# Decoder layer on one core: the gate over the row sum is multiplied into the softmax probabilities by VectorE, and the attention output is only copied from PSUM

## The chip, the cores and the metric

The kernel runs on one core of a Trainium2 chip. The core has five engines that run side by side, each with a queue of its own that it works through in order: TensorE (PE in the profile, its weight loads as PEld), VectorE (DVE), ScalarE (ACT), GpSimd (POOL) and SyncE (SP, which here only starts transfers). They meet through semaphores. The metric is the device time of one execution in microseconds (us); lower is better.

## The reference: what is computed

The layer takes 8 batches of 256 tokens of width 128, all in float32, and adds three parts to the tokens, each on a layer norm of what came before: gated causal attention with 16 heads of width 64, a retention over a context, and a mixture of 12 experts of which each token uses 3. The change lies in the attention:

```
x    = rmsnorm(layernorm(tokens)) * norm_w
q, k, v = x @ Wq, split(x @ Wkv)              # 16 heads of width 64
sim  = (q @ k^T) * 64**-0.5, masked above the diagonal
attn = softmax(sim)                           # exp(sim - rowmax) / rowsum
out  = attn @ v
out  = sigmoid(x @ Wg) * out                  # one gate per token and head
tokens + concat_heads(out) @ Wout
```

Division by the row sum and the gate are both one number per token (row of `attn`) and head. They may be multiplied into the row of `attn` before the product with V, or into the row of `out` behind it.

## The kernel before: how the work is tiled and ordered

The tokens of a batch are two tiles of 128 rows (`T = 2`). The 16 heads are taken two at a time, in 8 pairs (`PAIRS`), and a pair is one **step**, s = 0 to 7. Since the mask is causal, a pair and head has only three blocks of 128 x 128 probabilities (`BLOCKS = 3`): tile 0 of the rows against tile 0 of the columns, and tile 1 of the rows against both. They lie side by side in `p_sb[:, s % 2, h, :]`, 384 columns, rows of tokens on the partitions.

The stages of one pair s are spread over three steps, and each engine has the stages of different pairs in one step:

- TensorE in step s: `scores(s)` (L694: the mask as a small matmul, then q k^T into PSUM), `qk_of(s+1)` (L674: the projections of the next pair), `turn(s-1)` (L714: the blocks of probabilities are transposed, since the product with V wants columns on the partitions), `weigh(s-2)` (L729: the product with V, into the PSUM bank `ob`).
- VectorE in step s: `ratio(s-1)` (L1015: the reciprocal of the row sums, times the gates), `maxima(s)` (L1005: row maxima of the scores), further work of other stages, `scale_out(s-2)` (L1025: the product with V, turned, from PSUM into `oT`), further work.
- ScalarE in step s: `qk_out(s+1)` (L531), `probs(s)` (L535: four exponentials with their row sums), `pT_out(s-1)` (L544: the transposed blocks from PSUM to `pT`).

The product with V comes out turned: the tokens are its columns, the 64 values of a head its partitions. A factor per token is therefore one per column there, and the kernel before needs it in that form: `ratio` writes the factor, repeated over 64 columns for each head, as a 128 x 256 tile `rg`; `turn` transposes its two 128 x 128 blocks behind the probabilities (L726), into the fourth block of the PSUM banks `tb`; `pT_out` copies all four blocks; and `scale_out` multiplies the product by that block.

Around this, in the same queues, run the other parts of the layer for the batch before and the one before that. In steps 2 to 7 of a batch they are, for the batch before: `project` (L772, PE, step 2), `first_residual` (L1051, DVE, step 3), the retention's `state` and `read_state` (L789 and L1059, steps 4 and 5), `deviation` (L1046, DVE, steps 4 and 7), `second_residual` (L1072, step 6), `route_a` (L1086, step 7). In steps 0 and 1 the routing of tokens to experts for the batch before that: `choose` (L1097), `route_b` (L1106), `route_c` (L1119). `values` (L756, PE, step 1) computes V of the present batch and waits for `route_b` (`v_filled`), because they share a PSUM bank. GpSimd does the elementwise work of the retention (L399 to L441) and sends the rows to the experts (L456). The order of each queue is written out by hand and does not change at run time. When all 8 batches are through, the experts' matmuls follow, 36 tiles of 256 rows.

The semaphores of the change: `turn` waits in the kernel before for `a_P` (the exponentials of the pair are done) and `a_PT` (ScalarE has emptied the banks `tb`), transposes the six blocks of probabilities, then waits for `v_rg` and transposes the two blocks of `rg`. `maxima` gives `v_nm`, for which `probs` waits; `scale_out` gives `v_norm`, for which the next `weigh` waits, as it uses the same PSUM bank.

Of the kernel before, what the change touches and what calls it, by code (L numbers as in the profile page):

```python
# [11 lines left out]
ALU = mybir.AluOpType  # L12
ACT = mybir.ActivationFunctionType
AX = mybir.AxisListType

P = 128
B, S, D = 8, 256, 128
T = S // P
NT = B * T
H, DH = 16, 64  # L20
PAIRS = H // 2
BLOCKS = 3
# [50 lines left out]
def bc(ap, dim, n):  # L73

    shape = list(ap.shape)
    return ap.unsqueeze(dim).broadcast_to(shape[:dim] + [n] + shape[dim:])


def decoder(nc, x, ctx, norm_w, wq, wkv, wout, wg, f_wg, f_wup, f_bup, f_wdown, f_bdown, tables, out):
    with ExitStack() as stack:  # L80
        def sb(name, shape, dt=F32):
            return stack.enter_context(nc.sbuf_tensor(name, shape, dt))
# [4 lines left out]
        def sem(name):  # L87
            return stack.enter_context(nc.semaphore(name))
# [23 lines left out]
        ident = sb("ident", [P, P])  # L112
# [14 lines left out]
        gate = sb("gate", [P, T, H])  # L127
        v_sb = sb("v_sb", [P, T, H, DH])
        nmx = sb("nmx", [P, 2, 2, 2])
        p_sb = sb("p_sb", [P, 2, 2, BLOCKS * P])  # L130
        pT = sb("pT", [P, 2, 2, (BLOCKS + 1) * P])
        total = sb("total", [P, 2, T, 2])
        rr = sb("rr", [P, T, 2])
        rg = sb("rg", [P, 2, T, P])
        oT = sb("oT", [P, PAIRS, T, P])
        x1b = sb("x1b", [P, T, D])
        x2b = sb("x2b", [P, T, D])
# [82 lines left out]
        tb = [bank("tb_a"), bank("tb_b")]  # L220
        ob = bank("ob")
# [11 lines left out]
        def score_place(w, h):  # L233
# [15 lines left out]
        pe_S, pe_T, pe_PV, pe_Z, pe_XT, pe_G, pe_V, pe_OUT, pe_RET, pe_XN, pe_LG = (  # L249
            sem(n) for n in ("pe_S", "pe_T", "pe_PV", "pe_Z", "pe_XT", "pe_G", "pe_V", "pe_OUT",  # L250
                             "pe_RET", "pe_XN", "pe_LG"))
        v_nm, v_split, v_xlo, v_rg, v_norm, v_V, v_x1, v_x2, v_xn2, v_ret, v_xc3, v_xn3, v_lg, v_dl, v_xrn, v_chain = (
            sem(n) for n in ("v_nm", "v_split", "v_xlo", "v_rg", "v_norm", "v_V", "v_x1", "v_x2", "v_xn2", "v_ret", "v_xc3", "v_xn3",
                             "v_lg", "v_dl", "v_xrn", "v_chain"))
        a_P, a_PA, a_qk, a_hi_wv, a_PT, a_V, a_xT, a_xN, a_ge, a_xn3T, a_el = (
            sem(n) for n in ("a_P", "a_PA", "a_qk", "a_hi_wv", "a_PT", "a_V", "a_xT", "a_xN", "a_ge", "a_xn3T", "a_el"))
# [10 lines left out]
        def at(b, per, k):  # L267


            if isinstance(b, tuple):  # L270
                return b[0] * per + (b[1] * per + k)
            return b * per + k

        def wait(eng, s, value):
            if not isinstance(value, int) or value > 0:
                eng.wait_ge(s, value)
# [229 lines left out]
        def _(act):  # L506
# [37 lines left out]

            def pT_out(b, s):
                act.wait_ge(pe_T, at(b, PAIRS, s + 1))
                wait(act, v_norm, at(b, PAIRS, s - 1))
                for h in range(2):
                    ins = act.activation(pT[:, s % 2, h, :], tb[h][:, :], ACT.Copy)  # L549
                ins.then_inc(a_PT, 1)  # L550

            def v_out(b, n, src, t, half):
# [105 lines left out]
        def _(pe):  # L658
# [53 lines left out]
                ins.then_inc(pe_S, 1)  # L712

            def turn(b, s):  # L714
                pe.wait_ge(a_P, at(b, PAIRS, s + 1))

                wait(pe, a_PT, at(b, PAIRS, s))
                if s == 1:
                    pe.wait_ge(v_V, at(b, 2, 2))
                    pe.wait_ge(a_V, at(b, 2, 2))  # L720
                for h in range(2):
                    for k in range(BLOCKS):
                        pe.transpose(tb[h][:, k * P:(k + 1) * P], p_sb[:, s % 2, h, k * P:(k + 1) * P], ident[:, :])
                pe.wait_ge(v_rg, at(b, PAIRS, s + 1))
                for t in range(T):
                    ins = pe.transpose(tb[t][:, BLOCKS * P:], rg[:, s % 2, t, :], ident[:, :])  # L726
                ins.then_inc(pe_T, 1)

            def weigh(b, s):  # L729
# [204 lines left out]
        def _(dve):  # L934
# [42 lines left out]
            link1(first_moments(0, T))  # L977
            first_scale(0, T)

            CHAIN = 50  # L980
            sent = [0]

            def chain(i=None):


                def link(ins, carry=False):
# [3 lines left out]
                    ins.then_inc(v_chain, 1)  # L990
                    dve.wait_ge(v_chain, sent[0] if i is None else i * CHAIN + sent[0])
                    if carry:
# [22 lines left out]
            def ratio(b, s, link):  # L1015
                if s == 0:
                    dve.wait_ge(a_ge, at(b, 1, 1))
                    link(dve.tensor_scalar(gate1[:, :, :], gexp[:, :, :], 1.0, None, ALU.add))
                    link(dve.reciprocal(gate[:, :, :], gate1[:, :, :]))
                dve.wait_ge(a_P, at(b, PAIRS, s + 1))  # L1020
                link(dve.reciprocal(rr[:, :, :], total[:, s % 2, :, :]))
                dve.tensor_tensor(rg[:, s % 2, :, :].rearrange("p t (h d) -> p t h d", h=2), bc(rr[:, :, :], 3, DH),  # L1022
                                  bc(gate[:, :, 2 * s:2 * s + 2], 3, DH), ALU.mult).then_inc(v_rg, 1)

            def scale_out(b, s):  # L1025
                dve.wait_ge(pe_PV, at(b, PAIRS, s + 1))
                dve.tensor_tensor(oT[:, s, :, :], ob[:, 0:S].rearrange("p (t i) -> p t i", t=T),  # L1027
                                  pT[:, s % 2, :, BLOCKS * P:], ALU.mult).then_inc(v_norm, 1)

            def v_out(b, n, src, t, half):  # L1030
                dve.wait_ge(pe_V, at(b, 4, n))
# [103 lines left out]
            def step(cur, prev, nxt, older, s, link):  # L1135
# [16 lines left out]
                        deviation(link, brs3)  # L1152
                        route_a(prev, link)
                if (cur is not None or prev is not None) and (w := lagged(cur, prev, s, 2)) and (cur is not None or s < 2):
                    scale_out(*w)
                if cur is not None and s == 1:
                    v_out(cur, 2, zb, 1, 1)
                    v_out(cur, 3, tb[0], 0, 1)
# [155 lines left out]
```

## Time and profile before

Three executions took 597.10, 598.89 and 598.86 us, median 598.86. The profiled execution took 598.44 us; its span, from the first to the last instruction, is 596.7 us, so 1.7 us lie around the span.

| engine | busy us | share of the span | instructions |
|---|---|---|---|
| PE | 494.8 | 83% | 3713 |
| PEld | 396.7 | 66% | 3713 |
| DVE | 373.4 | 63% | 1285 |
| ACT | 317.4 | 53% | 965 |
| POOL | 276.7 | 46% | 404 |

How to read it: the attention with what runs beside it takes the span up to about 424 us, the experts the rest. The start of the first batch's attention is at about 12 us; from the second batch on the same pattern comes back every 46.8 us, and a batch can be read from any one of these periods. An engine's busy time counts its instructions from start to end, and ends of matmuls and of short VectorE instructions reach over the start of the next one, so the distance from start to start says more than the duration where instructions follow each other. In the waits, "PE tb_a L726 <- DVE rg L1022" says that TensorE stood idle ahead of the instruction of line 726 until VectorE's instruction of line 1022 had ended.

### The profile page before, as it was taken

What the parts mean: (1) busy time and instruction counts of PE and PEld (TensorE: products, weight loads), DVE (VectorE), ACT (ScalarE), POOL (GpSimd) and SP (SyncE); (2) the same over time, 40 slices, a digit from 0 to 9 for tenths busy, and PEclk for the clock granted to TensorE, in tenths of its full rate; (3) what the DMA queues carried; (4) which work ended last, traced back from release to release, by engine and by line L of the source; (5) the groups of instructions that cost most, each with busy time, mean ns of one, the idle gap of its engine ahead of it and who ended that gap; (6) DMA issues with size and microseconds to landing.
All of it is one profiled execution on the core that took longest, in us unless ns stands there. A gap on an engine that the chain in (4) does not pass through costs nothing.

```text
span 596.7 us, 12888 instructions
## 1 busy us (share of the span) xinstructions
PE 494.8 (83%) x3713; PEld 396.7 (66%) x3713; DVE 373.4 (63%) x1285; ACT 317.4 (53%) x965; POOL 276.7 (46%) x404
## 2 busy tenths in 40 slices
PE   2989999999999999999999999735139999999910
PEld 1767857767766776775776785521039999999910
DVE  4764477678768858857867947824625555555418
ACT  4478557647656665755854854500026666666500
POOL 3400032842752653554355264384505777777730
PEclk9999999999999999999999999877559999999975
DMA  8000000000000000010010010067188898889246
GB/s 266 10 2 1 1 2 2 27 9 0 18 18 0 10 25 0 0 35 0 0 35 0 0 36 2 2 124 115 25 188 242 244 246 251 241 243 241 74 113 169
DMA packets 69418, 44.98 MB, mean 75 GB/s; under 512 B 10915, under 2 KB 62679, under 8 KB 69392
## 3 DMA queue, kind: packets, MB, share of 16 engines
q1 hardware_dynamic: 54704, 35.23, 22.6%
q0 software_dynamic: 3888, 6.47, 3.3%
q10 hardware_dynamic: 10800, 2.97, 2.7%
q8 instruction: 12, 0.20, 0.1%
q14 instruction: 14, 0.11, 0.1%
HBM read 33.89 MB, written 12.24 MB: 77 GB/s over the span
## 4 chain that ended last, share of the span: by engine, by line
PE 40%; POOL 21%; issue 20%; DVE 14%; DMA 3%; SPq 1%; POOLq 0%; ACT 0%; DVEq 0%; ACTq 0%
POOL tokens_by_expert L464 8%; PE ob L909 5%; PE zb L909 5%; POOL kv L422 5%; PE sc L671 4%; PE xb L799 3%; PE zb L671 3%; PE sc L710 3%; POOL kq L407 3%; PE ob L737 3%; DVE prod L1068 2%; PE tb_a L671 2%; DVE x_all L1287 2%; PE tb_b L671 2%; POOL kq L405 2%
## 5 line engine op out<-in xcount | busy, mean ns | idle before, releaser
L496 POOL DMA_INDIRECT results_by_token<-y_sb,row_i x72 | 83.6, 1162 | 29.0 <-issue 28.7
L533 ACT ACTIVATE qk<-zb 128x512 f32<-128x512 f32 x64 | 38.3, 598 | 101.4 <-PE zb L671 101.4
L542 ACT ACTIVATE p_sb<-sc,nmx 128x256 f32<-128x256 f32 x128 | 60.9, 476 | 0.0
L710 PE MATMUL sc<-qk 64*128 64x256 f32 (+1 forms) x512 | 60.6, 356 | 0.2 <-ACT qk L533 0.2
L1027 DVE TENSOR_TENSOR oT<-ob,pT 128x256 f32<-128x256 f32 x64 | 26.9, 420 | 52.6 <-PE ob L737 52.6
L445 POOL TENSOR_TENSOR spare_p<-tri 128x1 f32<-128x1 f32 x60 | 11.7, 194 | 103.8 <-DVE xn L1083 71.9
L540 ACT ACTIVATE p_sb<-sc,nmx 128x128 f32<-128x128 f32 x128 | 47.1, 368 | 22.3 <-DVE nmx L1009 21.8
L737 PE MATMUL ob<-pT,v_sb 128*64 128x256 f32 (+1 forms) x512 | 56.8, 344 | 0.4 <-DVE oT L1027 0.4
L710 PEld LDWEIGHTS sc<-qk 64*128 64x128 f32 x512 | 45.0, 190 | 15.5 <-issue 10.0
L464 POOL DMA_INDIRECT tokens_by_expert<-packed,slot_i x48 | 47.2, 984 | 13.7 <-issue 12.8
L631 ACT ACTIVATE wup_hi<-wup_sb 128x512 fp32r<-128x512 f32 x36 | 22.8, 634 | 57.5 <-issue 35.8
L799 PE MATMUL xb<-kv,tri 128*128 128x512 f32 x64 | 36.2, 648 | 16.9 <-DVE prod L1068 16.2
L1068 DVE TENSOR_TENSOR prod<-xb,qt 128x512 f32<-128x512 f32 x32 | 22.1, 690 | 37.6 <-PE xb L799 23.7
L433 POOL TENSOR_TENSOR sum<-prod 128x256 f32<-128x256 f32 x32 | 23.3, 728 | 48.0 <-DVE prod L1068 48.0
L737 PEld LDWEIGHTS ob<-pT,v_sb 128*64 128x64 f32 x512 | 31.6, 138 | 19.3 <-issue 9.2
L405 POOL TENSOR_TENSOR kq<-xn,tab 128x256 f32<-128x256 f32 x8 | 5.8, 730 | 82.4 <-DVE xn L1043 82.4
L1009 DVE TENSOR_REDUCE nmx<-sc 128x2 f32<-128x512 f32 x64 | 43.5, 680 | 0.0
L671 PE MATMUL zb<-xT_hi,wqk_hi 128*128 128x256 f32 x112 | 40.4, 361 | 0.6 <-ACT xN_hi L521 0.6
L549 ACT ACTIVATE pT<-tb_b 128x512 f32<-128x512 f32 x64 | 39.7, 621 | 0.0
L549 ACT ACTIVATE pT<-tb_a 128x512 f32<-128x512 f32 x64 | 39.1, 611 | 1.2 <-PE tb_b L726 1.2
L1022 DVE TENSOR_TENSOR rg<-rr,gate 128x256 f32<-128x256 f32 x64 | 36.0, 562 | 2.3
L909 PE MATMUL ob<-wdn_sb,hT 128*128 128x128 f32 x288 | 35.1, 275 | 0.0
(237 smaller groups left out, 1430.8 us busy)
## 6 DMA issues: line engine op xcount, KB each, us to landing
wup_sb<-in_L_ffn_Wup SPq DMA_DIRECT2D x36, 256.0 KB
wdn_sb<-in_L_ffn_Wdown SPq DMA_DIRECT2D x36, 256.0 KB
xg<-tokens_by_expert SPq DMA_DIRECT2D x36, 129.0 KB
tokens_by_expert<-padding SPq DMA_DIRECT2D x12, 258.0 KB, 5.3
bdn_now<-in_L_ffn_bdown ACTq DMA_DIRECT2D x36, 64.0 KB
results_by_token<-y_sb,row_i POOLq DMA_INDIRECT x72
wkv_sb<-in_L_attn_Wkv SPq DMA_DIRECT2D x2, 512.0 KB, 6.3
ctx_b<-in_ctx SPq DMA_DIRECT2D x8, 128.0 KB, 2.1
```

What stands on the lines that cost most here:

```text
L464: pool.indirect_dma_start(out=xs, out_offset=bass.IndirectOffsetOnAxis(ap=slot_i[:, t, k:k + 1], axis=0), in_=packed[:, t, k, :], in_offse ...
L496: pool.indirect_dma_start(out=ys, out_offset=bass.IndirectOffsetOnAxis(ap=row_i[:, u, a:a + 1], axis=0), in_=y_sb[:, u, a, :], in_offset=None,
L533: act.activation(qk[:, :, :].rearrange("p h j -> p (h j)"), zb[:, :], ACT.Copy).then_inc(a_qk, 1)
L540: act.activation(p_sb[:, w, h, 0:P], sc[:, k, S:S + P], ACT.Exp, bias=nmx[:, w, 0, n:n + 1], accum_out=total[:, w, 0, h:h + 1])
L542: act.activation(p_sb[:, w, h, P:3 * P], sc[:, k, 0:S], ACT.Exp, bias=nmx[:, w, 1, n:n + 1], accum_out=total[:, w, 1, h:h + 1]).then_inc(a ...
L549: ins = act.activation(pT[:, s % 2, h, :], tb[h][:, :], ACT.Copy)
L671: ins = pe.matmul(o, lhs[l], rhs[m], start=(n == 0), stop=(last and n == 2), skip_group_check=True)
L710: ins = pe.matmul(sc[:, score_bank(w, h), o:o + n], qk[r, 0, t * P:(t + 1) * P], qk[r, 1, 0:n], start=False, stop=(t == 0), skip_group_che ...
L737: ins = pe.matmul(ob[h * DH:(h + 1) * DH, t * P:S], v_sb[:, t, 2 * s + h, :], pT[:, s % 2, h, t * S:(2 + t) * P], start=(t == 0), stop=(t ...
L799: pe.matmul(xb[:, :], tri[:, :], kv[:, t, half, :], start=(t == 0), stop=True).then_inc(pe_RET, 1)
L909: ins = pe.matmul((zb, ob)[u % 2][:, a * D:(a + 1) * D], hT[:, u % 2, n, a * P:(a + 1) * P], wdn_sb[:, u, n, :], start=(n == 0), stop=(n = ...
L1009: dve.tensor_reduce(nmx[:, w, 1, :], sc[:, w:w + 2, 0:S], AX.X, ALU.max, negate=True).then_inc(v_nm, 1)
```

## The change

`ratio` no longer spreads the factor over 128 x 256. It multiplies reciprocal and gate as a tile of four columns (two row tiles, two heads), and four `tensor_scalar` instructions then multiply the blocks of probabilities in `p_sb` in place, each by one column of factors: two of 128 columns (row tile 0, both heads), two of 256 (row tile 1). `turn` waits for these four (`v_scaled`) ahead of its first transpose and no longer transposes a factor. `pT_out` copies three blocks instead of four and has one wait less. The product with V is copied from PSUM by `tensor_copy`. `CHAIN` counts the links of VectorE's own semaphore in one batch: one more per pair.

```diff
-        pT = sb("pT", [P, 2, 2, (BLOCKS + 1) * P])
+        pT = sb("pT", [P, 2, 2, BLOCKS * P])
-        rg = sb("rg", [P, 2, T, P])
+        rg = sb("rg", [P, T, 2])
...
             def pT_out(b, s):
                 act.wait_ge(pe_T, at(b, PAIRS, s + 1))
-                wait(act, v_norm, at(b, PAIRS, s - 1))
                 for h in range(2):
-                    ins = act.activation(pT[:, s % 2, h, :], tb[h][:, :], ACT.Copy)
+                    ins = act.activation(pT[:, s % 2, h, :], tb[h][:, 0:BLOCKS * P], ACT.Copy)
                 ins.then_inc(a_PT, 1)
...
             def turn(b, s):
-                pe.wait_ge(a_P, at(b, PAIRS, s + 1))
+                pe.wait_ge(v_scaled, at(b, PAIRS, s + 1))
...
                 for h in range(2):
                     for k in range(BLOCKS):
-                        pe.transpose(tb[h][:, k * P:(k + 1) * P], p_sb[:, s % 2, h, k * P:(k + 1) * P], ident[:, :])
-                pe.wait_ge(v_rg, at(b, PAIRS, s + 1))
-                for t in range(T):
-                    ins = pe.transpose(tb[t][:, BLOCKS * P:], rg[:, s % 2, t, :], ident[:, :])
+                        ins = pe.transpose(tb[h][:, k * P:(k + 1) * P], p_sb[:, s % 2, h, k * P:(k + 1) * P], ident[:, :])
                 ins.then_inc(pe_T, 1)
...
-            CHAIN = 50
+            CHAIN = 58
...
                 dve.wait_ge(a_P, at(b, PAIRS, s + 1))
                 link(dve.reciprocal(rr[:, :, :], total[:, s % 2, :, :]))
-                dve.tensor_tensor(rg[:, s % 2, :, :].rearrange("p t (h d) -> p t h d", h=2), bc(rr[:, :, :], 3, DH),
-                                  bc(gate[:, :, 2 * s:2 * s + 2], 3, DH), ALU.mult).then_inc(v_rg, 1)
-
-            def scale_out(b, s):
+                link(dve.tensor_tensor(rg[:, :, :], rr[:, :, :], gate[:, :, 2 * s:2 * s + 2], ALU.mult))
+                for t, c in ((0, slice(0, P)), (1, slice(P, BLOCKS * P))):
+                    for h in range(2):
+                        ins = dve.tensor_scalar(p_sb[:, s % 2, h, c], p_sb[:, s % 2, h, c], rg[:, t, h:h + 1], None, ALU.mult)
+                ins.then_inc(v_scaled, 1)
+
+            def out_turned(b, s):
                 dve.wait_ge(pe_PV, at(b, PAIRS, s + 1))
-                dve.tensor_tensor(oT[:, s, :, :], ob[:, 0:S].rearrange("p (t i) -> p t i", t=T),
-                                  pT[:, s % 2, :, BLOCKS * P:], ALU.mult).then_inc(v_norm, 1)
+                dve.tensor_copy(oT[:, s, :, :].rearrange("p t i -> p (t i)"), ob[:, 0:S]).then_inc(v_norm, 1)
```

## Rows read from the trace of the kernel before

**Rows 1.** Stretches: us, busy us (instructions) of PE, PEld, DVE, ACT, POOL, PEclk, DMA.

```profile
30.00:35.00 5.00, 3.00 (x26) 1.81 (x23) 3.84 (x16) 2.50 (x10) 0.00 (x0) 1.00 0.02 5
...
199.23:246.03 46.80, 44.29 (x331) 32.95 (x330) 34.03 (x123) 29.14 (x97) 22.76 (x36) 1.00 0.03 11
...
380.00:385.00 5.00, 3.17 (x23) 2.01 (x25) 3.59 (x23) 2.28 (x5) 0.03 (x1) 0.79 0.00 0
```

**Rows 2.** Waits in one period, 152.45 to 199.23: us in total, times, longest.

```profile
PE xb L671 <- DVE filled L1117: 1.0, 1, 1.0
...
PE xb L799 <- DVE prod L1068: 0.8, 1, 0.8
...
PE tb_a L726 <- DVE rg L1022: 0.2, 1, 0.2
```

**Rows 3.** Timeline of PE: first transposes in steps 3 to 7, 0, 1, 2.

```profile
168.46 0.49 PE L723 MATMUL tb_a<-ident,p_sb 128*128 128x128 f32 x3
...
173.53 0.49 PE L723 MATMUL tb_a<-ident,p_sb 128*128 128x128 f32 x3
...
180.88 0.49 PE L723 MATMUL tb_a<-ident,p_sb 128*128 128x128 f32 x3
...
187.04 0.49 PE L723 MATMUL tb_a<-ident,p_sb 128*128 128x128 f32 x3
...
191.07 0.49 PE L723 MATMUL tb_a<-ident,p_sb 128*128 128x128 f32 x3
...
195.69 0.52 PE L723 MATMUL tb_a<-ident,p_sb 128*128 128x128 f32 x3
...
199.74 0.49 PE L723 MATMUL tb_a<-ident,p_sb 128*128 128x128 f32 x3
...
207.48 0.49 PE L723 MATMUL tb_a<-ident,p_sb 128*128 128x128 f32 x3
```

**Rows 4.** Timeline of DVE: reciprocals of the row sums, same eight steps.

```profile
167.52 0.26 DVE L1021 RECIPROCAL rr<-total 128x4 f32<-128x4 f32 x1
...
172.34 0.17 DVE L1021 RECIPROCAL rr<-total 128x4 f32<-128x4 f32 x1
...
181.01 0.18 DVE L1021 RECIPROCAL rr<-total 128x4 f32<-128x4 f32 x1
...
185.87 0.17 DVE L1021 RECIPROCAL rr<-total 128x4 f32<-128x4 f32 x1
...
190.06 0.17 DVE L1021 RECIPROCAL rr<-total 128x4 f32<-128x4 f32 x1
...
194.92 0.17 DVE L1021 RECIPROCAL rr<-total 128x4 f32<-128x4 f32 x1
...
199.00 0.18 DVE L1021 RECIPROCAL rr<-total 128x4 f32<-128x4 f32 x1
...
207.81 0.18 DVE L1021 RECIPROCAL rr<-total 128x4 f32<-128x4 f32 x1 [0.51 <-DVE w_all L1133]
```

**Rows 5.** Groups of DVE by line and shape: busy us, mean ns | idle before.

```profile
L1027 DVE TENSOR_TENSOR oT<-ob,pT 128x256 f32<-128x256 f32 x64 | 26.9, 420 | 52.6 <-PE ob L737 52.6
...
L1247 DVE CAST xgT_hi<-xb 128x256 fp32r<-128x256 f32 x18 | 7.5, 416 | 12.8 <-PE xb L888 12.8
...
L1083 DVE TENSOR_SCALAR xn<-xc,brs 128x128 f32<-128x128 f32 x16 | 3.8, 280 | 0.0
...
L1001 DVE TENSOR_SCALAR xrn<-x_all,mv,rs 128x128 f32<-128x128 f32 x4 | 1.2, 342 | 0.0
```

**Rows 6.** Timeline of all engines in step 4: start us, us.

```profile
171.94 0.48 DVE L1043 TENSOR_SCALAR xn<-x1b,bmv 128x128 f32<-128x128 f32 x2
...
172.51 0.72 POOL L405 TENSOR_TENSOR kq<-xn,tab 128x256 f32<-128x256 f32 x1 [4.76 <-DVE xn L1043]
172.55 0.97 DVE L1022 TENSOR_TENSOR rg<-rr,gate 128x256 f32<-128x256 f32 x1
```

**Rows 7.** The chain that ended last, in step 7: start us, us.

```profile
191.89 0.11 PE tb_a L726
```

More of the change, by code:

```diff
@@ L251, in decoder @@
                              "pe_RET", "pe_XN", "pe_LG"))
-        v_nm, v_split, v_xlo, v_rg, v_norm, v_V, v_x1, v_x2, v_xn2, v_ret, v_xc3, v_xn3, v_lg, v_dl, v_xrn, v_chain = (
-            sem(n) for n in ("v_nm", "v_split", "v_xlo", "v_rg", "v_norm", "v_V", "v_x1", "v_x2", "v_xn2", "v_ret", "v_xc3", "v_xn3",
+        v_nm, v_split, v_xlo, v_scaled, v_norm, v_V, v_x1, v_x2, v_xn2, v_ret, v_xc3, v_xn3, v_lg, v_dl, v_xrn, v_chain = (
+            sem(n) for n in ("v_nm", "v_split", "v_xlo", "v_scaled", "v_norm", "v_V", "v_x1", "v_x2", "v_xn2", "v_ret", "v_xc3", "v_xn3",
                              "v_lg", "v_dl", "v_xrn", "v_chain"))
@@ L1154, in step @@
                 if (cur is not None or prev is not None) and (w := lagged(cur, prev, s, 2)) and (cur is not None or s < 2):
-                    scale_out(*w)
+                    out_turned(*w)
                 if cur is not None and s == 1:
```

## The prediction

> **What bounds the kernel now.** I read the stretches first, to find what is full while the attention runs. In one period of 46.80 us TensorE is busy 44.29, VectorE 34.03, ScalarE 29.14, GpSimd 22.76, and the transfers do next to nothing [rows 1]. TensorE's queue is the bound: it stands still for only 2.5 us. Next I read who waits for whom in a period. TensorE's own waits are short: 1.0 us ahead of the values for the routing, 0.8 for the retention's products, 0.2 for the factor tile `rg` [rows 2]. The other engines wait for TensorE. So a microsecond taken from TensorE's queue is worth almost a microsecond, and a microsecond by which something makes TensorE wait costs almost one. That decides what to read next, which is not VectorE's busy share (it has 12.8 us free in a period) but how early, in each step, VectorE has its factor ready compared with the moment at which TensorE begins to transpose. The timelines of the two queues give that: the first transpose of each step [rows 3] and the reciprocal with which `ratio` begins [rows 4]. The reader is to see that the two stand close: in steps 3 and 4 the reciprocal starts 0.94 and 1.19 us ahead of the transposes, and in steps 5 and 2 it starts 0.13 and 0.33 behind them. Today that is harmless, because only the last two of eight transposes need VectorE's result, behind six of 0.11 us [rows 7].
>
> **The change part by part.**
>
> *What TensorE is rid of.* Two transposes a step, 0.11 us each in the chain (one of the two stands in [rows 7]): 0.22 a step, 1.76 a period, 14.1 over the 64 steps. The wait for `rg` goes too, 0.2 a period [rows 2].
>
> *What ScalarE is rid of.* A quarter of the columns of each copy to `pT`, and one wait. ScalarE is idle for 17.7 of 46.8 us [rows 1] and TensorE needs `pT` only a step later, so I cost this at nothing. If ScalarE became the bound it would be a gain, not a loss.
>
> *The product with V.* A multiplication of 256 columns from PSUM took 420 ns, a plain copy with conversion of the same size from PSUM 416 [rows 5]. Nothing, at most 0.004 a step.
>
> *What VectorE gets.* The factor is now four columns wide. I take for it what the reciprocal of four columns takes from its start to the next start, 0.21 (172.34 to 172.55) [rows 4, 6]. Then four scalings. The nearest row for the short ones is a `tensor_scalar` with one column of factors on 128 columns, 280 ns [rows 5]; two in a row took 0.48, so they start 0.20 apart [rows 6]. No row shows 256 columns of that kind from SBUF. Below, it is no longer than the 128 (0.28); above, as long as the 256 columns from PSUM (0.42) [rows 5]. I take the middle, 0.35, starting the next after 0.27.
>
> The Trainium skill, "VectorE: DVE Perf Modes", section "The perf-mode tier table", says that a float32 `tensor_scalar` between SBUF tiles runs at two elements a cycle; an estimate from it, 128 more columns for some 0.07 us, gives the same 0.35, and at one element a cycle it would be 0.41 and the forecast some 7 us higher. No row here shows which.
>
> From the start of the reciprocal to the end of the last scaling that is 0.21 + 0.21 + 0.20 + 0.20 + 0.27 + 0.35 = 1.44 us. With 0.05 until TensorE sees it (an estimate; the semaphore gaps in these timelines are of that size) TensorE may begin to transpose 1.49 after the reciprocal's start. On VectorE's queue the last scaling makes room after 0.27, so the step takes 1.36; before it took 0.21 and, for `rg` at 0.42 [rows 5] less the 0.08 by which a next instruction starts ahead of an end, 0.34. That is 0.81 more. `maxima` is queued behind it, ScalarE's exponentials wait for that, and the next ratio and the second mask matmul of the next step wait for those.
>
> *The moved wait.* All of `turn` now stands behind the scaling, and behind `turn` in TensorE's queue the product with V and the next scores. Reciprocal's start plus 1.49 less the transposes' start, from rows 3 and 4, with the waits of the present order kept:
>
> - step 3: 167.52 + 1.49 - 168.46 = 0.55
> - step 4: 172.34 + 1.49 - 173.53 = 0.30
> - step 5: 181.01 + 1.49 - 180.88 = 1.62
> - step 6: 185.87 + 1.49 - 187.04 = 0.32
> - step 7: 190.06 + 1.49 - 191.07 = 0.48
> - step 0: 194.92 + 1.49 - 195.69 = 0.72
> - step 1: 199.00 + 1.49 - 199.74 = 0.75
> - step 2: 207.81 + 1.49 - 207.48 = 1.82
>
> TensorE is late in every step, 6.56 us a period. The delays don't pile up: VectorE's next `ratio` begins after work that itself waits for TensorE's product with V, so a stalled TensorE moves the next reciprocal with it and the distance comes back.
>
> *Three corrections.* (a) In step 1 `route_b` is behind the ratio on VectorE and the values wait for it [rows 2]. It ends 0.81 later, TensorE arrives 0.75 - 0.22 = 0.53 later: 0.3 more. (b) When GpSimd works on two SBUF tiles, VectorE can stand: in step 4 `rg`, of 256 columns, took 0.97 and ended 0.29 after GpSimd's instruction of 0.72 [rows 6], where VectorE's other two-input instruction of 256 columns takes 0.42 [rows 5]. The five new instructions cross such work in steps 4 and 6 at least; one such hold each is 0.55, together 1.1. Below zero it can't be; above, a hold for every second instruction in steps 1, 4 and 6 is about 3. (c) Some of TensorE's present waits end no later in the new order and are absorbed: the 0.8 for the products and part of the 1.0 for the routing [rows 2]. I take 1.1 away; the bounds are 0 and 1.8.
>
> The Trainium skill, "SBUF — State Buffer", section "SBUF: two separate sides", says that VectorE in a two-port mode or with two SBUF inputs and GpSimd lock each other out for a whole instruction. The 0.97 above agrees with it for two inputs; by it the four scalings could be held as well, which is the third rival below.
>
> *The sum.* A period: 6.56 - 1.76 - 0.2 + 0.3 + 1.1 - 1.1 = 4.9 us. Batches 2 to 7 are such periods or nearly: 6 x 4.9 = 29.4. Batch 1 has no routing beside it, so the 1.8 of step 2 and the 0.3 go: 2.8. Batch 0 has neither; there the longer loop from ratio over maxima and exponentials to the next ratio counts, between nothing and 8 x (0.72 - 0.22) = 4.0 us: I take 1.5. The last pair's ratio, behind which nothing else is left to do, adds 0.89 - 0.22 = 0.7. Together 34.4. The experts behind it keep their length and start later. The profiled execution was 598.44 us, span 596.7 and 1.7 around it; 0.4 below the median of the three. So 632.8 beside the profile, and against the median some 633.
>
> **The rivals.**
>
> *The scaling is hidden, and only the saving is left: faster.* VectorE has 12.8 us free in a period and needs 8 x 0.81 = 6.5. If the reciprocal started 1.49 us ahead of the transposes in every step, the 14.1 us of transposes would be the result: 584.8. It decides at that distance. For it: steps 4 and 6 lack only 0.3. Against: all eight lack something, two of them 1.6 and more, and no freed engine moves the reciprocal earlier, since what is ahead of it on VectorE waits for TensorE. If saving and stalls just met, it would be no change.
>
> *Half of the stalls are absorbed.* TensorE, late at `turn`, may find its other waits (the products, the routing, the mask) gone to a greater part, and the scalings may follow each other closer than 0.20. At 2.4 us a period: 6 x 2.4 + 1.4 + 0.8 + 0.4 = 17, so 616. For it: the absorbed waits of [rows 2] add up to 2. Against: the retention's products are VectorE's own work and move later with it.
>
> *Holds by GpSimd in most scalings.* Each of the four is held once in steps 1, 4 and 6: some 3 us a period in place of 1.1, and the maxima behind them late as well, 7.5 a period: 6 x 7.5 + 5 + 2 + 1 = 53, so 652. For it: GpSimd's two-input work stands in just those steps, 22.8 us busy in a period [rows 1]. Against: a held VectorE lets GpSimd finish, and its work there is short.
>
> *TensorE's clock falls.* With more waits the granted clock could go from 2.4 to 1.2 GHz. Before the fall in 380 to 385 (0.79 granted) TensorE was busy 3.17 of 5 us [rows 1]. In 30 to 35 it was busy 3.00 of 5 and kept 1.00 [rows 1], and after the change a period still has about 42.5 of 52. If the clock were low for a tenth of the six periods, some 31 us, 30 more would be added: 663.
>
> **How the numbers follow.** Forecast 0.68 (its own range 620 to 648: 3.1 to 6.9 us a period, which takes in 0.28 to 0.42 for the long scaling and the bounds of holds and absorption), half absorbed 0.12, holds 0.09, clock 0.05, hidden scaling 0.04, no change 0.02. What a measurement of this kernel can tell from no change is about 0.3%, 1.8 us. Slower by more: 0.68 + 0.12 + 0.09 + 0.05 = 0.94. Faster 0.04, same 0.02. The range of 8 in 10 goes from 613 to 652: it leaves out the faster cases, no change, the clock and part of the holds.
>
> **What would show it.** Right: in the waits of a period, TensorE ahead of line 723's transposes for VectorE's scaling, in all or nearly all steps, 5 to 8 us together, most in steps 2 and 5; TensorE's period near 51.7; its busy time down by about 2 x 0.11 a step; four scalings a step of 0.28, 0.28, 0.35, 0.35 in VectorE's groups; ScalarE waiting longer for the maxima. Wrong: a period of 46.8 or less with no such wait (then VectorE was early enough), scalings well off 0.3, a granted clock below 1.00 between 30 and 380 us, or stalls of the predicted size that don't lengthen the period.

## The result, and the profile after

The changed kernel takes 675.43 us (median; 674.5 to 677.77), the kernel before 599.31 beside it: a ratio of 1.127, 95% interval 1.125 to 1.130. It is slower by 76 us where 34 were forecast, and above the range, which ended at 652. The profiled execution took 674.27, span 672.5. The lines of the changed kernel stand a little higher: the reciprocal is L1017, the small factor L1018, the four scalings L1021, the copy from PSUM L1026, the turning L722, the product with V L733.

Engines of the changed kernel over the span (busy us, share, instructions):

```profile
PE 500.3 (74%) x3585; PEld 389.9 (58%) x3585; DVE 448.0 (67%) x1541; ACT 305.7 (45%) x965; POOL 273.1 (41%) x404
```

VectorE has 74.6 us more, which is almost the whole difference, and by its share it still has a third of the span free. This average misleads, as will be seen.

Stretches, with the columns of [rows 1]: one period, then 4 or 5 us of two later periods:

```profile
199.85:256.14 56.29, 43.91 (x315) 31.31 (x313) 44.08 (x155) 27.64 (x99) 22.29 (x34) 1.00 0.03 9
...
293.00:297.00 4.00, 2.43 (x6) 1.95 (x7) 1.81 (x5) 0.60 (x1) 1.09 (x1) 0.71 0.11 33
352.00:357.00 5.00, 4.57 (x14) 3.44 (x14) 1.99 (x7) 0.60 (x1) 0.00 (x0) 0.66 0.09 26
```

The period grew from 46.8 to 56.3, TensorE does the same work in it and VectorE 10 us more: the two are now level. The other periods of this kind take 57.5 to 58.2; in them the granted clock goes down to the lower of its two levels (1.2 of 2.4 GHz) for a few us right behind TensorE's wait in step 1, so that it is 0.71 and 0.66 in the two stretches shown.

Waits in that period, as [rows 2]:

```profile
ACT p_sb L540 <- DVE nmx L1005: 10.2, 7, 1.8
PE tb_a L722 <- DVE p_sb L1021: 8.7, 8, 1.5
...
DVE oT L1026 <- PE ob L733: 5.7, 3, 4.6
...
PE xb L670 <- DVE filled L1115: 3.3, 1, 3.3
```

TensorE waits for the scalings in all eight steps, as forecast, for 8.7 us where 6.56 were forecast. But its wait for the routing went from 1.0 to 3.3, and ScalarE's for the maxima from 2.7 to 10.2.

VectorE's reciprocals in steps 3 to 7, 0, 1, 2 and 3 again, as [rows 4]:

```profile
194.67 0.17 DVE L1017 RECIPROCAL rr<-total 128x4 f32<-128x4 f32 x1
199.85 0.17 DVE L1017 RECIPROCAL rr<-total 128x4 f32<-128x4 f32 x1
209.46 0.18 DVE L1017 RECIPROCAL rr<-total 128x4 f32<-128x4 f32 x1
215.16 0.17 DVE L1017 RECIPROCAL rr<-total 128x4 f32<-128x4 f32 x1
220.40 0.17 DVE L1017 RECIPROCAL rr<-total 128x4 f32<-128x4 f32 x1
226.04 0.17 DVE L1017 RECIPROCAL rr<-total 128x4 f32<-128x4 f32 x1
230.63 0.18 DVE L1017 RECIPROCAL rr<-total 128x4 f32<-128x4 f32 x1
243.11 0.18 DVE L1017 RECIPROCAL rr<-total 128x4 f32<-128x4 f32 x1 [0.51 <-DVE w_all L1131]
250.97 0.17 DVE L1017 RECIPROCAL rr<-total 128x4 f32<-128x4 f32 x1
```

The distances of these rows are the lengths of the steps as VectorE goes through them; "the way 1 to 2" stands below for the distance from the reciprocal of step 1 to that of step 2. They turned out to be the best single view of this case; the experiments are compared by them in a table below.

The scalings by shape (busy us, mean ns), and one set of four that nothing disturbs, in step 7:

```profile
L1021 DVE TENSOR_SCALAR p_sb<-p_sb,rg 128x256 f32<-128x256 f32 x128 | 45.6, 398 | 0.0
...
L1021 DVE TENSOR_SCALAR p_sb<-p_sb,rg 128x128 f32<-128x128 f32 x128 | 41.4, 365 | 2.3
```

```profile
220.40 0.17 DVE L1017 RECIPROCAL rr<-total 128x4 f32<-128x4 f32 x1
220.60 0.16 DVE L1018 TENSOR_TENSOR rg<-rr,gate 128x4 f32<-128x4 f32 x1
220.80 1.01 DVE L1021 TENSOR_SCALAR p_sb<-p_sb,rg 128x128 f32<-128x128 f32 x4
```

From the reciprocal's start to the last scaling's end are 1.41 us (1.44 forecast), and 43 of the 64 sets take 1.01. The others, and all that raises the means, are in steps 1, 4 and 6. Step 1:

```profile
231.04 2.18 DVE L1021 TENSOR_SCALAR p_sb<-p_sb,rg 128x128 f32<-128x128 f32 x4
...
233.15 0.73 POOL L410 TENSOR_TENSOR kt<-kq 128x256 f32<-128x256 f32 x1
...
233.95 3.86 POOL L422 TENSOR_TENSOR kv<-kt,ctx_b 128x1024 f32<-128x1024 f32 x2
234.07 1.87 DVE L1107 TENSOR_TENSOR hw<-hit,el 128x24 f32<-128x24 f32 x1
...
236.39 1.46 DVE L1110 TENSOR_TENSOR cwb<-hw,er 128x24 f32<-128x24 f32 x1
...
238.08 0.16 DVE L1115 TENSOR_TENSOR filled<-filled,xb 128x12 f32<-128x12 f32 x1
```

and the same work in step 1 of the kernel before:

```profile
200.49 0.26 DVE L1109 TENSOR_TENSOR hw<-hit,el 128x24 f32<-128x24 f32 x1
...
201.19 0.50 DVE L1112 TENSOR_TENSOR cwb<-hw,er 128x24 f32<-128x24 f32 x1
...
202.42 0.15 DVE L1117 TENSOR_TENSOR filled<-filled,xb 128x12 f32<-128x12 f32 x1
202.54 3.87 POOL L422 TENSOR_TENSOR kv<-kt,ctx_b 128x1024 f32<-128x1024 f32 x2
```

Before, the routing (`hw` to `filled`) was through just ahead of GpSimd's two outer products `kv`. The scalings, themselves stretched to 2.18, push it behind their start, and now each product holds one of the routing's small two-input instructions until it ends: `hw` to 235.9, `cwb` to 237.8. From reciprocal to `filled` the way grew from 3.42 to 7.45 us, and TensorE waits for it.

### The profile page after: what moved, and what is told of

It reads as the page before. It is cut to its first block, busy times and chain, and to the rows that moved or that the text cites. A ratio compares the mean times of both kernels' runs of the same rounds, so it can differ in the third digit from the quotient of the medians.

```text
span 672.5 us, 12874 instructions
## 1 busy us (share of the span) xinstructions
PE 500.3 (74%) x3585; PEld 389.9 (58%) x3585; DVE 448.0 (67%) x1541; ACT 305.7 (45%) x965; POOL 273.1 (41%) x404
## 4 chain that ended last, share of the span: by engine, by line
PE 41%; DVE 39%; issue 10%; POOL 4%; DMA 2%; ACT 2%; DVEq 1%; SPq 0%; POOLq 0%; ACTq 0%
DVE p_sb L1021 10%; PE ob L905 5%; PE zb L905 5%; PE sc L670 4%; PE ob L733 4%; PE xb L781 4%; PE tb_a L670 3%; DVE rg L1018 3%; PE xb L795 3%; DVE nmx L1005 3%; PE tb_a L722 3%; PE tb_b L670 2%; PE zb L670 2%; DVE x_all L1285 2%; PE tb_b L722 2%
## 5 line engine op out<-in xcount | busy, mean ns | idle before, releaser
L722 PE MATMUL tb_a<-ident,p_sb 128*128 128x128 f32 x192 | 35.6, 295 | 68.6 <-DVE p_sb L1021 68.6
L1021 DVE TENSOR_SCALAR p_sb<-p_sb,rg 128x128 f32<-128x128 f32 (+1 forms) x256 | 81.7, 382 | 2.3
L722 PEld LDWEIGHTS tb_a<-ident,p_sb 128*128 128x128 f32 x192 | 20.4, 143 | 80.3 <-DVE p_sb L1021 73.3
L1026 DVE COPY oT<-ob 128x256 f32<-128x256 f32 x64 | 27.0, 422 | 51.6 <-PE ob L733 50.9
L733 PE MATMUL ob<-pT,v_sb 128*64 128x256 f32 (+1 forms) x512 | 57.8, 348 | 0.5 <-DVE oT L1026 0.5
L464 POOL DMA_INDIRECT tokens_by_expert<-packed,slot_i x48 | 47.5, 990 | 13.7 <-issue 12.8
L733 PEld LDWEIGHTS ob<-pT,v_sb 128*64 128x64 f32 x512 | 32.0, 140 | 20.0 <-issue 10.1
L670 PE MATMUL zb<-xT_hi,wqk_hi 128*128 128x256 f32 x112 | 39.7, 354 | 0.8 <-ACT xN_hi L521 0.8
```

What stands on the lines that cost most here:

```text
L464: pool.indirect_dma_start(out=xs, out_offset=bass.IndirectOffsetOnAxis(ap=slot_i[:, t, k:k + 1], axis=0), in_=packed[:, t, k, :], in_offse ...
L670: ins = pe.matmul(o, lhs[l], rhs[m], start=(n == 0), stop=(last and n == 2), skip_group_check=True)
L722: ins = pe.transpose(tb[h][:, k * P:(k + 1) * P], p_sb[:, s % 2, h, k * P:(k + 1) * P], ident[:, :])
L733: ins = pe.matmul(ob[h * DH:(h + 1) * DH, t * P:S], v_sb[:, t, 2 * s + h, :], pT[:, s % 2, h, t * S:(2 + t) * P], start=(t == 0), stop=(t ...
L1021: ins = dve.tensor_scalar(p_sb[:, s % 2, h, c], p_sb[:, s % 2, h, c], rg[:, t, h:h + 1], None, ALU.mult)
```

## The experiments

**Everything but the scalings.**

```diff
-                link(dve.tensor_tensor(rg[:, :, :], rr[:, :, :], gate[:, :, 2 * s:2 * s + 2], ALU.mult))
-                for t, c in ((0, slice(0, P)), (1, slice(P, BLOCKS * P))):
...
-                ins.then_inc(v_scaled, 1)
+                dve.tensor_tensor(rg[:, :, :], rr[:, :, :], gate[:, :, 2 * s:2 * s + 2], ALU.mult).then_inc(v_scaled, 1)
```

> The changed kernel without its four scalings (the gate and row sum are left out of the result); reciprocal, small product and the moved wait stay. Theory A (the turn waits for the length of the scaling, and GpSimd's two-input work then holds VectorE's routing in step 1): late by 0.5 to 0.8 us in steps 5 and 2 alone, 1.96 a period saved on TensorE; period 45.5 to 46.5, total 588 to 598, holds of the routing small again. Theory B (the wait ahead of the first transpose costs, whatever stands before it): period over 52, total over 635.

591.59 us, 7.7 below before. All of the loss, 84 us, comes in with the four scalings; the rest of the change, early wait included, is a small gain.

**Only the early wait, in the kernel before.**

```diff
-                pe.wait_ge(v_rg, at(b, PAIRS, s + 1))        # between the blocks and rg
+                pe.wait_ge(v_rg, at(b, PAIRS, s + 1))        # ahead of the first transpose
```

> The kernel before with one line moved: the turn waits for the factor tile ahead of its first transpose instead of ahead of the seventh. Theory A: late by some 1.0 and 0.8 us in steps 2 and 5, next to nothing elsewhere: 1.5 us a period, total 605 to 614. Theory B: most of the changed kernel's 76 us are here, total over 645.

611.55 us (ratio 1.020, 1.012 to 1.029). Steps 2 and 5, where the forecast had the factor latest, grew by 0.87 and 0.31 us. The total is in the expected range. Of the two waits, that of step 2 was priced nearly right (0.87 against 1.0), that of step 5 at more than twice its size (0.31 against 0.8).

**Scalings that nobody waits for.**

```diff
+        p_off = sb("p_off", [P, 2, BLOCKS * P])
...
-                        ins = dve.tensor_scalar(p_sb[:, s % 2, h, c], p_sb[:, s % 2, h, c], rg[:, t, h:h + 1], None, ALU.mult)
+                        ins = dve.tensor_scalar(p_off[:, h, c], p_sb[:, s % 2, h, c], rg[:, t, h:h + 1], None, ALU.mult)
...
-                pe.wait_ge(v_scaled, at(b, PAIRS, s + 1))
+                pe.wait_ge(a_P, at(b, PAIRS, s + 1))
```

> The changed kernel, but the four scalings write a tile that nobody reads, and the turn waits only for the exponentials (the gate and row sum are left out of the result). It has VectorE's whole added work without TensorE's wait for it. Theory A: the turn's stalls (5.4 us a period outside step 1) are gone, step 1 keeps a part of its holds: total 598 to 625. If the wait were all of it: 585 to 592. If VectorE's load as such were the cause: over 650.

662.59 us: a miss for theory A, the forecast's own, and in the range given for VectorE's load as such (over 650). Without TensorE's wait 71 of the 84 us remain, the outer products of GpSimd still in place. A stretch of it, steps 5 to 1 of a period, columns of [rows 1]:

```profile
203.50:233.00 29.50, 20.28 (x160) 14.82 (x158) 26.25 (x96) 16.47 (x60) 10.79 (x17) 0.96 0.00 0
```

VectorE is busy 26.25 of 29.5 us, TensorE 20.28. The chain of waits runs through it on VectorE, but for 2.0 us of TensorE's retention products in step 5. So a second theory, D in the expectations: in steps 4 to 1 VectorE's queue was full already, and there each added microsecond counts in full, whoever waits for its result.

**No outer products on GpSimd**, but for one column, after the first batch:

```diff
-                for t in range(T):
+                if isinstance(b, tuple):
+                    ins = pool.tensor_tensor(kv[:, 0, 0, 0:1], kt[:, 0, 0:1], ctx_b[:, 0, 0:1], ALU.mult)
+                for t in range(0 if isinstance(b, tuple) else T):
```

> The changed kernel, where GpSimd leaves out the two outer products of each later batch but one column (the retention's result is wrong). Theory A: the routing's two-input instructions fall from 1.45 and 1.16 us back to 0.2 to 0.5, TensorE's wait for the routing from 3.3 to about 1, its clock stays at full in the periods: 4 to 5 us a period less, total 640 to 652. Theory C (the scaling's own length is all of it, holds are covered by waits that are there anyway): 668 or more.

645.69 us, in theory A's range. The way 1 to 2 is back from 12.5 to 14.4 us at 9.5, and the granted clock stays at 1.00 in it. The holds by `kv` and what follows them, the fall of the clock among it, cost 30 us.

**The outer products ahead of the packing**, in the changed kernel and in the one before:

```diff
                 keep((i, 0))
+                outer((i, 1))
                 pack((i, 0))
-                outer((i, 1))
```

> The changed kernel, with GpSimd's outer products of the next batch's row put ahead of the packing on its queue, so that the 3.9 us of them no longer lie beside VectorE's routing and late scalings of step 1 but some steps earlier. Theory (place of the holds): step 1 falls from 11.5-14 us to 8.5-9.5, the wait of TensorE for the filled blocks from 3.3 a period to near 1, the granted clock keeps to its upper level in the periods, and the outer products hold VectorE in a full step instead for at most 1.5 us a period; 642 to 662 us. Rival (VectorE's queue is full wherever the holds fall, so that place is indifferent): 668 to 680 us.

> The kernel before, with GpSimd's outer products of the next batch's row put ahead of the packing. Theory (place of the holds): before has only 1.0 us a period of wait for the filled blocks in step 1, so little is to be had: 590 to 600 us. Rival (the holds meet VectorE's full steps instead, about 2 us a period of them): 606 to 615 us.

677.88 and 625.78 us. The theory of place missed in both kernels; its rival, by which the place is indifferent, held for the changed kernel (668 to 680), and for the kernel before both ranges were too low. The way 1 to 2 did fall, to 8.5 us, but the way 7 to 0 went from 5.64 to 9.4 and the way 0 to 1 from 4.6 to between 4.8 and 8.2. The changed kernel's step 7:

```profile
220.92 4.75 DVE L1021 TENSOR_SCALAR p_sb<-p_sb,rg 128x128 f32<-128x128 f32 x4
...
221.55 3.97 POOL L422 TENSOR_TENSOR kv<-kt,ctx_b 128x1024 f32<-128x1024 f32 x2
```

The four scalings, 1.01 us by themselves, lasted 4.75 and ended 0.15 behind `kv`. In the kernel before the same move costs 27 us, 4.4 a period, 3.3 of it in the way 7 to 0 (8.19 in place of 4.86). So the place does not decide alone: in the way 7 to 0 as in the way 1 to 2 the outer products meet a VectorE that has no room, and the hold counts. The clock is in both totals as well, with a share that stays open: behind the moved holds it stood at 0.50 from 225 to 230 in the changed kernel and from 208 to 212 in the kernel before. The old place was the good one only as long as the routing was through before them.

**The product with V ahead of the turning**, in both kernels. In step 2 the output projection, which stood between the two, moves ahead of the turning with it:

```diff
+                if prev is not None and s == 2:
+                    project(cur, prev).then_inc(pe_OUT, 1)
+                if (w := lagged(cur, prev, s, 2)) and (cur is not None or s < 2):
+                    weigh(*w)
                 if (w := lagged(cur, prev, s, 1)) and (cur is not None or s < 1):
                     turn(*w)
-                if prev is not None and s == 2:
-                    project(cur, prev).then_inc(pe_OUT, 1)
...
-                if (w := lagged(cur, prev, s, 2)) and (cur is not None or s < 2):
-                    weigh(*w)
```

> The changed kernel, with TensorE's products with V put ahead of the turning of the scaled blocks, so that TensorE stands some 0.6 to 1 us less at each turn. Theory D (VectorE's queue, not TensorE's wait, sets steps 4 to 1): the step lengths of steps 4 to 7 change by less than 0.3 us each, 655 to 675 us. Theory A, the forecast's own (the wait at the turn sets the step): each of the eight stalls shrinks by the length of the products, 5 us a period at least, below 645 us.

> The kernel before, with TensorE's products with V ahead of the turning. Theory D: in before VectorE's queue is nearly full in steps 4 to 1, and the order on TensorE changes only when the product's tile is there for VectorE's scaling copy: earlier by the length of a turning, up to 0.3 us a step, 583 to 598 us. Rival (TensorE's order is indifferent because the scores of the next step come at the same time): 597 to 602 us.

655.01 us for the changed kernel, at the lower edge of theory D's range. VectorE's waits for the product over the whole run, in the changed kernel:

```profile
DVE oT L1026 <- PE ob L733: 50.9, 31, 4.8
```

and with the new order:

```profile
DVE oT L1026 <- PE ob L733: 22.3, 14, 4.1
```

TensorE's wait does lengthen a step, as the forecast had it: the product is late behind `turn`, VectorE's copy of it waits in its queue, and the next ratio stands behind that copy. But by the reciprocals the gain lies from step 2 to step 4 alone (7.86 to 5.57, 5.18 to 4.63); the ways from 4 to 1 changed by 0.1 or less. In the way 2 to 3 the moved projection has an unknown part in it.

The kernel before with this order takes 589.80 us, ratio 0.984 (0.980 to 0.987): 1.6% less than before, and less than either kernel. The way 2 to 3 is 5.2 us in place of 6.5, the way 0 to 1 3.7 in place of 4.1. One of its periods, columns of [rows 1]:

```profile
154.00:199.16 45.16, 44.21 (x330) 33.06 (x330) 34.17 (x122) 28.98 (x97) 22.68 (x35) 1.00 0.04 12
```

TensorE's idle time is 0.95 us a period in place of 2.5.

**The scalings on ScalarE**, in the changed kernel's order and with the product and the projection ahead of the turning:

```diff
+            def scaled(b, s):
+                act.wait_ge(v_scaled, at(b, PAIRS, s + 1))
+                for t, c in ((0, slice(0, P)), (1, slice(P, BLOCKS * P))):
+                    for h in range(2):
+                        ins = act.activation(p_sb[:, s % 2, h, c], p_sb[:, s % 2, h, c], ACT.Copy, scale=rg[:, t, h:h + 1])
+                ins.then_inc(a_scaled, 1)
...
-                pe.wait_ge(v_scaled, at(b, PAIRS, s + 1))
+                pe.wait_ge(a_scaled, at(b, PAIRS, s + 1))
```

> The changed kernel, with the four scalings done by ScalarE (a copy with the ratio as its scale, some 1.3 us a step, ahead of its copy of the next step's queries) instead of VectorE. TensorE's turn still waits for them. Theory D (VectorE's full queue and GpSimd's holds make the loss): VectorE's queue is as short as in the kernel without scalings (45.7 us a period), the turn's wait costs up to 0.7 us a step more, step 1 falls to 7.5-9 us; 603 to 632 us. Theory A (what TensorE waits for at the turn makes the loss, whoever scales): the scaled blocks are no earlier than after the change, 645 us or more.

> The changed kernel, with the four scalings on ScalarE and TensorE's products with V ahead of the turning. Theory D: of what the turn's wait costs with the scalings on ScalarE the products cover most, 590 to 612 us. Rival: ScalarE's queue is then the bound (exponentials, turned copies and scalings, 4.6 us a step in the short steps), above 612 us.

656.69 and 607.97 us: the first a miss for theory D and in the range of theory A (645 or more), the second in theory D's range. The first kernel in step 2 (L549 are the scalings, L742 the product, L1031 its copy, L1026 the reciprocal):

```profile
237.35 1.49 ACT L549 ACTIVATE p_sb<-p_sb,rg 128x128 f32<-128x128 f32 x4 [1.74 <-DVE rg L1027]
...
244.91 0.87 PE L742 MATMUL ob<-pT,v_sb 128*64 128x256 f32 x8
245.83 0.42 DVE L1031 COPY oT<-ob 128x256 f32<-128x256 f32 x1 [7.55 <-PE ob L742]
246.76 0.17 DVE L1026 RECIPROCAL rr<-total 128x4 f32<-128x4 f32 x1
```

Here VectorE has room and stands 7.55 us for the product, which is behind the turning and the output projection, and these behind ScalarE's scalings. What sets this step is the ring ratio, scaling, turning, product, copy, next ratio. With the product ahead of the turning the ring is open, and 49 us go. Some 10 of them are the clock, by the rows of the first kernel: in batches 2 and 4 to 6 the way 2 to 3 takes 9.8 to 10.0 us at a granted 0.83, and 8.34 at 1.00 in batch 3; the way 5 to 6 takes 7.77 at 0.78 in batches 2 and 3, and 6.19 at 1.00 in the next three. In the second kernel these ways keep 1.00. A full VectorE queue and this ring are two limits, and the change met both.

**The copy from PSUM on ScalarE**, the scalings left on VectorE:

```diff
-                dve.wait_ge(pe_PV, at(b, PAIRS, s + 1))
-                dve.tensor_copy(oT[:, s, :, :].rearrange("p t i -> p (t i)"), ob[:, 0:S]).then_inc(v_norm, 1)
...
+                    act.wait_ge(pe_PV, at(w[0], PAIRS, w[1] + 1))
+                    act.activation(oT[:, w[1], :, :].rearrange("p t i -> p (t i)"), ob[:, 0:S], ACT.Copy).then_inc(v_norm, 1)
```

> The changed kernel, with the copy of the product from PSUM on ScalarE instead of VectorE (0.42 us a step off VectorE's queue; the scalings stay there). Theory D: the steps that VectorE's queue sets (4, 5, 6, 7) shorten by 0.2 to 0.42 us each, 1 to 2.5 us a period in all, 655 to 669 us. Rival (VectorE's queue has room): the same as after the change within 4 us, or slower, as ScalarE gets the copy.

650.62 us, 25 below the changed kernel and below theory D's 655 to 669: a larger gain than expected. By the reciprocals 0.25 to 0.56 went from the ways 4 to 5, 6 to 7, 7 to 0 and 0 to 1 each (0.42 off the queue), none from 5 to 6, and 1.8 from steps 2 to 4, where the ring was cut as well. So it bears out both limits and tells them apart less cleanly than meant.

**Scalings unwaited, no outer products**, the two edits above together:

> The kernel in which the four scalings go to a tile that nobody reads and TensorE doesn't wait for them, and in which GpSimd leaves out the outer products of the later batches but one column: what is left of the change is the length of the scalings in VectorE's queue. Theory D, if its parts add: 675.4 - 12.8 (unwaited) - 29.7 (no outer products) = 633, 625 to 640 us, and so some 41 us above the kernel without scalings. Rival (the queue alone costs little, the two other parts take each other's place): below 615 us.

631.29 us, in theory D's range: the parts add to within 2 us. Its reciprocals, steps 3 to 3:

```profile
181.30 0.17 DVE L1020 RECIPROCAL rr<-total 128x4 f32<-128x4 f32 x1
185.91 0.17 DVE L1020 RECIPROCAL rr<-total 128x4 f32<-128x4 f32 x1
195.50 0.18 DVE L1020 RECIPROCAL rr<-total 128x4 f32<-128x4 f32 x1
201.13 0.17 DVE L1020 RECIPROCAL rr<-total 128x4 f32<-128x4 f32 x1
206.37 0.17 DVE L1020 RECIPROCAL rr<-total 128x4 f32<-128x4 f32 x1
212.01 0.17 DVE L1020 RECIPROCAL rr<-total 128x4 f32<-128x4 f32 x1
216.50 0.18 DVE L1020 RECIPROCAL rr<-total 128x4 f32<-128x4 f32 x1
226.04 0.18 DVE L1020 RECIPROCAL rr<-total 128x4 f32<-128x4 f32 x1 [0.51 <-DVE w_all L1134]
232.25 0.17 DVE L1020 RECIPROCAL rr<-total 128x4 f32<-128x4 f32 x1
```

Distances from one reciprocal to the next, us, in one period of four kernels (before from [rows 4], its last by the period of 46.8):

| from step to step | before | no scalings | unwaited, no outer products | after |
|---|---|---|---|---|
| 3 to 4 | 4.82 | 4.60 | 4.61 | 5.18 |
| 4 to 5 | 8.67 | 8.42 | 9.59 | 9.61 |
| 5 to 6 | 4.86 | 4.66 | 5.63 | 5.70 |
| 6 to 7 | 4.19 | 3.96 | 5.24 | 5.24 |
| 7 to 0 | 4.86 | 4.62 | 5.64 | 5.64 |
| 0 to 1 | 4.08 | 4.07 | 4.49 | 4.59 |
| 1 to 2 | 8.81 | 8.54 | 9.54 | 12.48 |
| 2 to 3 | 6.5 | 6.81 | 6.21 | 7.86 |
| sum | 46.8 | 45.7 | 50.95 | 56.3 |

From the second column to the third come the scalings, for which nobody waits, and two smaller things go: TensorE's wait for the factor, by the row 2 to 3 worth some 0.6 us, and the outer products, which without the scalings hold one short instruction of the routing (`slot_i`, 0.54 us, against 0.17 without them). In five of eight rows the scalings cost 0.97 to 1.28 us, about the 1.01 that the four take when nothing holds them; in 3 to 4 and 2 to 3 nothing, in 0 to 1 0.42. These five are where VectorE's queue has no room. Some holds are in the third column too: beside GpSimd's shorter instructions the four take 1.98 us in step 4, 1.26 in step 6 and 2.18 in step 1. From the third column to the last come TensorE's wait, seen in 2 to 3 and 3 to 4, and the outer products, in 1 to 2.

The medians as a sum: 599.3 before; 7.7 saved (591.6 without scalings); 39.7 for the scalings in VectorE's queue, the holds just named in it and the two smaller things taken off (631.3); 14.4 for TensorE's wait for them (645.7, no outer products); 29.7 for the outer products, the clock's fall in it (675.4). The shares depend a little on the order: with the outer products in place TensorE's wait is worth 12.8 (675.4 less 662.6).

## Why the prediction was wrong

The direction was right, and so were the steps that ask what an operation takes: the four scalings 1.01 us together where nothing holds them, 1.41 from the reciprocal's start to their end, the copy at 422 ns like the multiplication, TensorE late in every step. Others were not.

**The step that failed first: "The delays don't pile up: VectorE's next `ratio` begins after work that itself waits for TensorE's product with V".** By it the 0.81 that each step adds to VectorE's queue shifts with TensorE's stall and costs nothing, but for the 0.3 of step 1. That holds in 2 to 3 and 3 to 4 alone. Nor are the 12.8 us that VectorE has free in a period room for it: 5.4 of them lie in these two ways. From the reciprocal of step 5 to that of step 1 the kernel before has this:

```profile
181.01:199.00 17.99, 17.69 (x143) 13.03 (x141) 14.91 (x59) 13.93 (x49) 3.77 (x10) 1.00 0.00 0
```

VectorE's 14.91 of 17.99 look like 3 us of room. In its timeline only two gaps of that stretch are waits for another engine:

```profile
185.26 0.69 DVE L1068 TENSOR_TENSOR prod<-xb,qt 128x512 f32<-128x512 f32 x1 [1.75 <-PE xb L799]
...
197.67 0.43 DVE L1027 TENSOR_TENSOR oT<-ob,pT 128x256 f32<-128x256 f32 x1 [0.39 <-PE ob L737]
```

The first of the two is no room either. It is the end of a round trip that VectorE begins: TensorE's matmuls for the retention wait there for VectorE's `prod` before. In the kernel with scalings unwaited and no outer products the gap is as long as before, though the way 5 to 6 has grown by 0.97 over the kernel without scalings:

```profile
198.50 1.13 PE L797 MATMUL xb<-kv,ones 128*128 128x512 f32 x2 [1.47 <-DVE prod L1069]
...
200.53 0.69 DVE L1069 TENSOR_TENSOR prod<-xb,qt 128x512 f32<-128x512 f32 x1 [1.75 <-PE xb L798]
```

The rest is small change between 59 instructions, mostly short ones of which each waits for the one before. Ahead of steps 6, 7 and 0 VectorE had nothing to give. TensorE's queue (17.69) and VectorE's were both full there. The 39.7 us of the sum stand in no term of the forecast; the forecast's 39 us of stalls (6 x 6.56) came to 14.4, since TensorE's wait costs little in a step that VectorE's queue sets. Without the outer products the changed kernel takes 645.7 us, inside the forecast's own range of 620 to 648. That number would have been right by luck, on another path.

**Correction (b), the holds, was mis-sized: 1.1 us a period, bounded by 3.** By the rows of after: scalings 2.18 + 1.97 + 1.26 less 3 x 1.01, 2.4; two factors of 0.71 in place of 0.16, 1.1; and `hw` and `cwb` 3.33 where before had 0.76, 2.6. Together 6.1, of which 5.0 are new, as the factors' 1.1 was there before (`rg` 0.97 in place of 0.42 in steps 4 and 6). In the total the outer products alone are 29.7 us, where the forecast had 6 x 1.1 for all holds. The bound counted only the five new instructions, not those that they push into a neighbour's work, and it took GpSimd's instructions for short, by one of 0.72 [rows 6], where the two of step 1 are 1.95 each. The rival of the holds, at 0.09, named this cause, and its price of 7.5 a period, 652 in all, was too small as well.

**The clock** was a rival at 0.05 for itself, and it came on top. In the period of 12.48 from step 1 to 2 it did not fall; in the other five of batches 2 to 7, counted from 0, that way takes 13.4 to 14.4. The way is the same up to the values' matmuls, which begin 7.66 us behind the reciprocal in either kind of period. From there to the next scores TensorE is busy throughout, in batch 4 and in batch 5 (columns of [rows 1]):

```profile
238.29:241.15 2.86, 2.86 (x12) 2.17 (x12) 1.44 (x3) 0.60 (x1) 0.00 (x0) 1.00 0.16 46
294.57:299.02 4.45, 4.45 (x13) 3.31 (x13) 1.48 (x3) 0.60 (x1) 0.00 (x0) 0.62 0.10 29
```

These 1.6 us are the whole difference of the two ways (14.04 and 12.48), so the clock is some 7 us of the loss in all. The rival's price was too high: 30 us for 31 at the lower level, where the 0.62 of this row, some 3.4 us at that level, cost 1.6. What brings the fall on stays open: it did not come in the periods without outer products (645.7), but it did in those that were also unwaited (below).

**The gain** was to be 15.7 us with the wait for `rg`; without scalings 7.7 came, as the early wait keeps a part (8.54 and 6.81 in the table against 8.81 and 6.5: what step 1 gains step 2 pays back).

The Trainium skill, "SBUF — State Buffer", section "SBUF: two separate sides", has VectorE in a two-port mode and GpSimd exclude each other for a whole instruction, whichever starts first. The forecast cited it for its third rival and gave that a small chance, since GpSimd's "work there is short". The traces agree with the rule in the one order that they show, GpSimd first: with the outer products moved, two scalings of 256 columns beside the two outer products of 2.0 us took 2.04 each, against 0.35 alone.

## What to carry to other kernels

Before calling an engine free, measure the distance from one recurring instruction to the next in each step, and ask of each gap in a queue whether what ends it had itself waited for that queue: such a gap moves with the queue and is no room, and a share over a period hides a queue that is full in half of it. Where an in-order queue both feeds a stage and drains the stage behind it, follow the whole ring (ratio, scaling, turning, product, copy, ratio); putting TensorE's turning behind the product with V, and in step 2 behind the projection, gave 20 us in the changed kernel and 9 in the one before. And price a hold by the other engine's longest instruction near the new place, for all that is pushed there, not only for what is new.

## What the runs showed of the hardware that was not expected

- A VectorE `tensor_scalar` with one SBUF tile as input, 0.28 to 0.35 us alone, stands until the end of a GpSimd `tensor_tensor` that began before it: 4.75 us for four, beside 3.97 of `kv`. So does a two-input instruction of 24 columns: 1.87 us in place of 0.26.
- After TensorE stood for 3.3 us in step 1, the granted clock was 0.71 in 293 to 297 and 0.66 in 352 to 357, while it was at work again (2.43 of 4 and 4.57 of 5 us busy); in one of six periods with the same wait, 199.85 to 256.14, it stayed at 1.00. It fell as well in the kernel with scalings unwaited and no outer products, where TensorE's waits for the routing in batches 2 to 7 are 0.4 to 2.3 us. In the period shown (second row, right behind the first) that did not make the way 1 to 2 longer (9.54 against the 9.53 of the kernel that only lacks the outer products); in batches 2 and 7 the way took 11.1 and 10.7:

```profile
212.00:216.00 4.00, 2.34 (x25) 1.53 (x24) 3.82 (x21) 2.32 (x12) 0.00 (x0) 1.00 0.00 0
216.00:220.00 4.00, 4.00 (x23) 3.44 (x24) 3.86 (x11) 1.46 (x5) 3.68 (x8) 0.61 0.00 0
```
